# Routing of two mixture-of-experts layers moved, block by block, into the stages around it

## The chip, the cores and the metric

One core of one Trainium2 chip runs the whole kernel as one program. The metric is device time in microseconds (us). PE is TensorE (PEld its weight loads), DVE is VectorE, ACT is ScalarE, POOL is GpSimd, SP is the engine that only issues transfers and waits.

## The reference

Two layers over 4096 tokens (4 batches of 1024) of 256 numbers in float32. Each layer adds an attention and a feed-forward block to its input. The part that matters here is the feed-forward block with 8 experts, of which each token takes 2:

```python
# layer 0 (after a second RMS norm): router, 2 of 8 experts, and a shared expert for all tokens
logits = xf @ Wr.T + expert_bias
rw = softmax(logits); topw, topi = top_k(rw, 2); topw = softmax(topw)
shared = swiglu(xf, sW1, sW2, sW3)
h = silu(einsum('td,efd->etf', xf, eW1)) * einsum('td,efd->etf', xf, eW3)
out = shared + sum over the 2 chosen experts of topw * (h @ eW2)
# layer 1: softmax gate, 2 of 8 experts with ReLU and biases
probs = softmax(x @ gate_w + gate_b); top_s, top_i = top_k(probs, 2); top_s /= sum(top_s)
out = sum over the 2 chosen of top_s * (relu(x @ w1[j] + b1[j]) @ w2[j] + b2[j])
```

## The kernel before

The program is a row of nine stages. Each has its own buffers and semaphores, and ends with a barrier of all engines (`Stage.__exit__`), so nothing of one stage overlaps the next. A tile is 128 tokens; a block is 4 tiles, 512 tokens; there are 8 blocks and 32 tiles.

1. `project0` (L171): layer norm and projections of layer 0, one block at a time. At its start POOL clears the sorted part of the DRAM tensor `xs` with 18 transfers of 512 KB from a cleared buffer (L275 to L279), and waits for them.
2. `attend` (L456): both attentions of layer 0. SP only loads small tiles ahead of need.
3. `route0` (L814): per block, it loads both attention outputs `o`, the input `x` and its norm `xn` (L868 to L874), turns `o` on PE (L892), projects it (L906), adds it on DVE (L960 to L971), norms it to `nx` (L980), stores `nx` to `xs`, turns it and makes the router's logits (L918, L985). One buffer of each kind. `acc`, the running sum, stays in SBUF. POOL meanwhile splits the 9 experts' weights of layer 0 into two float32r parts (two casts L1000 and L1001, two subtractions L1003 and L1004 per expert).
4. `dispatch` d0 (L1010): all 4096 tokens at once, on DVE nearly alone: softmax, the 8 largest and their indices per tile (L1081, L1084), one-hot, a running count over tiles (L1105), counts over partitions by two matmuls with a triangle and with ones (L1061, L1062), the destination row of each token and choice (`pos`) in a list sorted by expert and padded to 128 rows per expert, and the table of the expert of each sorted block of 128 rows (L1123).
5. `moe` e0 (L1127): the shared expert over the 32 tiles as they stand (blocks 0 to 31), then 72 sorted blocks, 104 in all. While the shared blocks run, POOL scatters each loaded tile with 2 indirect transfers into its sorted rows of `xs` (L1229 to L1234). SP loads each block 8 ahead of need (ring of 8, L1183) and stores results (L1189); in its round it loads block n and stores block n-8. PE pipelines four steps in a tick of one block: turn, hidden, turn hidden, output (L1262, L1273, L1284, L1295), reading the expert's number from the table with a register load before two of them.
6. `project1` p1 (L1414): per block POOL gathers the two experts' rows of each token (8 indirect transfers, L1485) and the shared row (L1481), DVE combines them into `acc`, norms, PE turns and projects (L1498 to L1517) for attention and the gate of layer 1. `got` and `own` have one buffer: POOL starts block i+1 when DVE has combined block i.
7. `dispatch` d1, as 4.
8. `moe` e1: 72 sorted blocks. First the 32 tiles are staged and scattered by POOL (64 indirect transfers) while ACT and DVE load and split the weights of all 8 experts; PE waits for all weights (L1243) and SP for all scatters before the first sorted load (L1215 to L1217).
9. `attend1` a1 (L1620): attention of layer 1, the gather of the experts' rows and the output.

The order on each engine is that of the code: an engine whose next instruction waits runs nothing behind it.

Of the kernel before, what the change touches and what calls it, by code (L numbers as in the profile page):

```python
# [38 lines left out]
ROWS = (SORTED + SLOTS_MAX) * P  # L39
RING = 8  # L40
# [111 lines left out]
class Tally:  # L152
# [5 lines left out]
    def step(self, k=1):  # L158
        self.n += k
# [11 lines left out]
def project0(nc, I, scr, ident):  # L171


    with Stage(nc, "pj") as s:
# [55 lines left out]
        zero = s.sb("zero", [P, BT, DIM])  # L230
        zero_ok, zeroed = s.sem("zero_ok"), s.sem("zeroed")
# [224 lines left out]
def attend(nc, scr, ident):  # L456
# [6 lines left out]
    with Stage(nc, "at") as s:  # L463
# [49 lines left out]
        pad = s.sem("pad")  # L513
        CUT = 240
# [34 lines left out]
        def _(e):  # L549
            def load_stacks(bi, g):  # L550
# [14 lines left out]
            with e.Fori(0, BATCH) as bi:  # L565
# [13 lines left out]
                with e.Fori(1, QT) as t:  # L579
                    load_q2(bi * QT + t, 0)  # L580
                    load_q2(bi * QT + t, 1)

# [203 lines left out]
        def _(e):  # L786
            e.sem_inc(pmask, 2 * R)
            e.memset(v[:, :, DIM:], 0.0).then_inc(pad, 1)
# [17 lines left out]

def expert_weights(I, layer, x, ff):
# [6 lines left out]
def route0(nc, I, scr, ident, acc, lg, w1, w2):  # L814


    with Stage(nc, "rt") as s:
        FC = FF0 // P
        wo = [s.sb(f"wo{j}", [P, CH, DIM]) for j in range(2)]
        wr = s.sb("wr", [P, CH, EXPERTS])  # L820
        bo = s.sb("bo", [P, DIM])
        gbias = s.sb("gbias", [P, EXPERTS])
        o = [s.sb(f"o{j}", [P, BT, DIM]) for j in range(2)]
        x = s.sb("x", [P, BT, DIM])
        xn = s.sb("xn", [P, BT, DIM])
        nx = s.sb("nx", [P, BT, DIM])
        sq = s.sb("sq", [P, DIM])
# [5 lines left out]
        g2row = s.sb("g2row", [P, DIM])  # L833
        pT = s.ps("pT", [P, CH, BLK])
        pP = s.ps("pP", [P, 2, BT, DIM])
        pL = s.ps("pL", [P, BT, EXPERTS])
        loaded = s.sem("loaded")
        o_in = s.sem("o_in")
        x_in = s.sem("x_in")
        o_T = s.sem("o_T")  # L840
        nx_T = s.sem("nx_T")
        oT_ok = s.sem("oT_ok")
        proj = s.sem("proj")
        x2_ok = s.sem("x2_ok")
        sq_ok = s.sem("sq_ok")
        var_ok = s.sem("var_ok")
        root_ok = s.sem("root_ok")
        nx_ok = s.sem("nx_ok")
        nxT_ok = s.sem("nxT_ok")
        nx_stored = s.sem("nx_stored")  # L850
        logit = s.sem("logit")
        done = s.sem("done")
        dve = s.sem("dve")
        w_in = [s.sem(f"w_in{j}") for j in range(2)]
        w_hi = s.sem("w_hi")
# [29 lines left out]
        def _(e):  # L885
# [24 lines left out]
            def rest(i, last):  # L910
                if not last:
                    front(i + 1)
# [925 lines left out]
```

## Time and profile before

| | us |
|---|---|
| median of 3 runs | 4033.77 (4030.18 to 4035.52) |
| the profiled execution | 4025.69 |
| its span, first to last instruction | 4023.9 |
| granted TensorE clock, mean | 0.854 |

Busy shares of the span: PE 78%, DVE 73%, POOL 61%, ACT 60%. These are averages over stages of different kinds; what a stage is bound by is read from the rows of that stage.

### The profile page before, as it was taken

What the parts mean: (1) busy time and instruction counts of PE and PEld (TensorE: products, weight loads), DVE (VectorE), ACT (ScalarE), POOL (GpSimd) and SP (SyncE); (2) the same over time, 40 slices, a digit from 0 to 9 for tenths busy, and PEclk for the clock granted to TensorE, in tenths of its full rate; (3) what the DMA queues carried; (4) which work ended last, traced back from release to release, by engine and by line L of the source; (5) the groups of instructions that cost most, each with busy time, mean ns of one, the idle gap of its engine ahead of it and who ended that gap; (6) DMA issues with size and microseconds to landing.
All of it is one profiled execution on the core that took longest, in us unless ns stands there. A gap on an engine that the chain in (4) does not pass through costs nothing. (4 is left out here: it accounts for less than half of the span.)

```text
span 4023.9 us, 81163 instructions
## 1 busy us (share of the span) xinstructions
PE 3123.9 (78%) x22888; PEld 2134.6 (53%) x22889; DVE 2950.9 (73%) x5120; ACT 2426.0 (60%) x4263; POOL 2473.9 (61%) x1402
## 2 busy tenths in 40 slices
PE   6848778888787887878887888757599785099899
PEld 3525445555455554555555555546477553088666
DVE  3449999999999999999999999933433354266444
ACT  2328888888888888888888888823344311122211
POOL 3239989888988898888898988860420141600131
PEclk9967988888888889897888888867799887599999
DMA  5470000130000220000310000053332254622242
GB/s 210 167 138 5 6 9 7 24 71 7 6 9 6 40 56 6 9 7 6 56 40 9 6 6 9 5 165 105 122 112 83 84 186 159 224 70 71 98 146 83
DMA packets 214608, 264.45 MB, mean 66 GB/s; under 512 B 29972, under 2 KB 176660, under 8 KB 213972
## 3 DMA queue, kind: packets, MB, share of 16 engines
q1 hardware_dynamic: 172116, 180.45, 16.2%
q0 software_dynamic: 18048, 54.28, 3.9%
q10 hardware_dynamic: 24064, 25.17, 1.9%
q8 instruction: 175, 2.87, 0.3%
q14 instruction: 205, 1.68, 0.1%
HBM read 144.48 MB, written 115.34 MB: 65 GB/s over the span
## 5 line engine op out<-in xcount | busy, mean ns | idle before, releaser
L799 POOL TENSOR_SCALAR at_w<-at_sb,at_m 128x784 f32<-128x784 f32 x512 | 1148.2, 2243 | 246.1 <-DVE at_m L760 231.3
L618 PE MATMUL at_pT<-ident,at_w 128*128 128x128 f32 x5120 | 845.4, 317 | 324.7 <-ACT at_wT L701 293.1
L618 PEld LDWEIGHTS at_pT<-ident,at_w 128*128 128x128 f32 x5120 | 671.5, 162 | 735.8 <-ACT at_wT L701 511.3
L802 POOL TENSOR_TENSOR at_w<-at_w,at_sb 128x784 f32<-128x784 f32 x512 | 950.0, 1855 | 42.7
L681 ACT ACTIVATE at_sb<-at_pS 128x1024 f32<-128x1024 f32 x640 | 668.6, 1045 | 348.4 <-PE at_pS L606 203.5
L701 ACT ACTIVATE at_wT<-at_pT 128x512 f32<-128x512 f32 x1280 | 704.6, 616 | 6.4 <-PE at_pT L618 6.2
L760 DVE MAX8 at_m<-at_cut 128x8 f32<-128x1024 f32 x512 | 628.8, 1228 | 43.7
L737 DVE MAX8 at_m<-at_sb 128x8 f32<-128x1024 f32 x512 | 620.0, 1211 | 47.5 <-ACT at_sb L681 31.5
L691 ACT ACTIVATE at_w<-at_w,at_negm 128x1024 f32<-128x1024 f32 x512 | 595.8, 1164 | 57.2 <-POOL at_w L802 53.6
L755 DVE MATCH_REPLACE8 at_cut<-at_m,at_sb 128x1024 f32<-128x1024 f32 x512 | 618.2, 1207 | 1.9 <-issue 1.8
L608 PE MATMUL at_pS<-at_k,at_q 96*128 96x512 bf16 x1024 | 348.1, 425 | 64.6 <-issue 35.7
L606 PE MATMUL at_pS<-at_kc,at_q 64*128 64x512 f32 x512 | 363.1, 845 | 23.4 <-DMA at_kc<-scr_kcT 23.4
L1686 POOL DMA_INDIRECT a_got<-scr_ys,pos x64 | 61.0, 953 | 396.1 <-POOLq L57 274.2
L641 PE MATMUL at_pO<-at_wT,at_v 128*32 128x128 f32 x8192 | 294.2, 286 | 1.0 <-issue 1.0
L1273 PE MATMUL e_pH<-w,e_xT 128*128 x1056 | 292.6, 413 | 1.3 <-issue 0.4
L746 DVE SCALAR_TENSOR_TENSOR at_w<-at_sb,at_m 128x240 f32<-128x240 f32 x512 | 250.0, 488 | 0.0
L641 PEld LDWEIGHTS at_pO<-at_wT,at_v 128*32 128x32 f32 x8192 | 220.7, 114 | 52.8 <-issue 51.3
L1295 PE MATMUL e_pY<-w,e_hT 128*128 x1488 | 220.3, 292 | 0.5 <-issue 0.3
L1273 PEld LDWEIGHTS e_pH<-w,e_xT 128*128 128x128 f32 x1056 | 189.9, 190 | 50.3 <-issue 10.1
L1481 POOL DMA_DIRECT2D p_own<-scr_ys x8 | 6.4, 795 | 313.2 <-POOLq L57 248.4
L1233 POOL DMA_INDIRECT scr_xs<-e_xb,pos x128 | 128.0, 1000 | 105.3 <-DMA e_xb<-scr_xs 69.4
L606 PEld LDWEIGHTS at_pS<-at_kc,at_q 64*128 64x128 f32 x512 | 112.9, 243 | 145.4 <-issue 120.4
(212 smaller groups left out, 3961.7 us busy)
## 6 DMA issues: line engine op xcount, KB each, us to landing
e_xb<-scr_xs SPq DMA_DIRECT2D x208, 128.0 KB, 2.1
scr_ys<-e_yb SPq DMA_DIRECT2D x176, 128.0 KB, 1.7
at_q<-scr_qP SPq DMA_DIRECT2D x96, 128.0 KB, 4.9
at_k<-scr_kP SPq DMA_DIRECT2D x96, 128.0 KB, 7.3
scr_xs<-pj_zero POOLq DMA_DIRECT2D x18, 512.0 KB, 13.0
scr_o<-at_o ACTq DMA_DIRECT2D x64, 128.0 KB, 1.8
rt_o<-scr_o SPq DMA_DIRECT2D x16, 512.0 KB, 6.8
e_raw<-in_e_w ACTq DMA_DIRECT2D x16, 512.0 KB, 6.5
```

The costliest lines, as they stand in the source:

```text
L606: m = e.matmul(pS[:, u % 2, keys], q2[rows, blk // 2, :], kc[rows, keys], start=True, stop=True)
L618: m = e.transpose(pT[:, j, (c % 4) * P:(c % 4 + 1) * P], w[:, u % R, c * P:(c + 1) * P], ident[:])
L641: m = e.matmul(out, vals, wT[:, slot, c * P:(c + 1) * P], start=(c == 0), stop=(c == QT - 1), skip_group_check=True)
L681: e.activation(sb[:, u % R, :], pS[:, u % 2, :], ACT.Copy).then_inc(copied, 1)
L691: e.activation(w[:, u % R, :], (sb if dense(u) else w)[:, u % R, :], ACT.Exp, bias=negm[:, u % R:u % R + 1], accum_out=sums[:, u // TU, u ...
L701: e.activation(wT[:, u % RT, j * BANK:(j + 1) * BANK], pT[:, j, :], ACT.Copy).then_inc(pT_free[j], 1)
L737: e.max(m8[:, z, 0:8], sb[:, z, :]).then_inc(dve, 1)
L755: e.match_replace(cut[:], m8[:, z, 0:8], sb[:, z, :], NEG).then_inc(dve, 1)
L760: e.max(m8[:, z, 8:16], cut[:]).then_inc(thr_ok, 1)
L799: e.tensor_scalar(w[:, z, CUT:], sb[:, z, CUT:], m8[:, z, TOPK - 1:TOPK], None, ALU.is_ge).then_inc(pmask, 1)
L802: e.tensor_tensor(w[:, z, CUT:], w[:, z, CUT:], sb[:, z, CUT:], ALU.mult).then_inc(pmask, 1)
L1273: m = e.matmul(pH[j][:], xT[:, j, px, c, :], w1[:, pw, bass.ds(x, 1), c, :].rearrange("p x f -> p (x f)"), start=(i == 0 and c == 0), stop ...
```

## The change

- `dispatch` is gone, twice. A new class `Slots` does its work per block inside `route0` and `project1`: logits on PE, softmax without division, the top 8 and one-hot on DVE (`choose`), the ranks within a block by two matmuls (`rank`), the destination rows (`place`). The count so far is carried in `base`. In the diff below, a line of dots in `choose` stands for 4 max, 4 max-index, a copy and 2 comparisons, in `place` for 4 additions to `base`, an addition, a copy, 2 multiplications and a sum, in the POOL code of e1 for an expert's 2 casts and 2 subtractions, in the PE code of `project1` for the matmuls of the values and of the queries and keys (2 banks in turn).
- Each expert has its own region of 4096 rows in `xs`, so a row is known without the counts of later blocks. `xs` grows from 13312 to 43520 rows. After the last block `table` makes, in about 35 DVE steps, the expert and the first row of each sorted block (`tabx`, `tabr`) and the rows in `ys` (`py0`, `py1`).
- POOL scatters block i (8 indirect transfers) inside `route0` and `project1` as soon as its rows are known. In `route0` it does so between the splits of the experts' weights, in `project1` between the gathers.
- `moe` has no scatter. SP reads each block's row from `tabr` by a register load before its load. In e1 the weights are split by POOL alone, and PE waits per block for its expert's weights alone, in place of all of them.
- `acc` goes through DRAM: stored by `route0` (512 KB per block), loaded by `project1`.
- Buffers of `route0` and `project1` are doubled (tripled for `nx`, `xn` and `acc`), their block loops are unrolled, and DVE's share of `v` in `project1` goes to ACT; its `pP` has 2 banks in place of 4.
- The clearing of `xs` leaves `project0`. `attend` does it: 28 transfers of 1.4 MB on SP, one per query tile of 7 in 8, behind the loads of that tile; SP now waits once, at the stage's start, for POOL's clearing of two small buffers.
- The softmax of the two chosen weights (`cw`) moves to the end of `moe`.

```diff
@@ project0, gpsimd
-            e.memset(zero[:], 0.0).then_inc(zero_ok, 1)
-            e.wait_ge(zero_ok, 1)
-            for j in range(SLOTS_MAX // BT):
-                e.dma_start(tiled(scr["xs"], SORTED // BT + j), zero[:]).then_inc(zeroed, 16)
-            e.wait_ge(zeroed, 16 * (SLOTS_MAX // BT))
@@ attend, sync
+            e.wait_ge(pad, 1)
...
                     load_q2(bi * QT + t, 0)
                     load_q2(bi * QT + t, 1)
+                    at = TOK + (bi * (QT - 1) + t - 1) * (FILL * P)
+                    e.dma_start(scr["xs"][bass.ds(at, FILL * P), :].rearrange("(t p) d -> p t d", p=P),
+                                zero[:].unsqueeze(1).to_broadcast([P, FILL, DIM])).then_inc(zeroed, 16)
@@ class Slots
+    def rank(self, e, i):
...
+        e.wait_ge(self.both_ok, i + 1)
+        both = self.both[:].rearrange("p a x -> p (a x)")
+        e.matmul(self.pR[:, 0, :], self.tri[:], both, start=True, stop=True)
+        e.matmul(self.pR[:, 1, :], self.ones[:], both, start=True, stop=True).then_inc(self.ranked, 1)
+    def exp(self, e, i):
+        e.wait_ge(self.shifted, i + 1)
+        e.activation(self.pr[:], self.d[:], ACT.Exp).then_inc(self.exped, 1)
+    def choose(self, e, step, i):
+        e.wait_ge(self.logit, i + 1)
+        e.tensor_tensor(self.lg[:], self.pL[:], ..., ALU.add).then_inc(self.lg_ok, 1)
...
+        step(e.reduce_max(self.m[:], self.lg[:], AX_X))
+        e.tensor_tensor(self.d[:], self.lg[:], ..., ALU.subtract).then_inc(self.shifted, 1)
+        e.wait_ge(self.exped, i + 1)
+        e.reduce_sum(G["esum"][:, tiles], self.pr[:], AX_X)
...
+        e.tensor_tensor(self.both[:], G["oh"][:, 0, tiles, :], G["oh"][:, 1, tiles, :], ALU.add).then_inc(self.both_ok, 1)
+    def place(self, e, step, i):
+        e.wait_ge(self.ranked, i + 1)
...
+        e.tensor_copy(G["pos"][:, :, tiles], G["posf"][:, :, tiles]).then_inc(self.pos_ok, 1)
+    def scatter(self, e, xs, i, rows):
+        for a in range(BT):
+            for j in range(2):
+                e.indirect_dma_start(xs[:, :], ...pos[:, j, t:t + 1]..., rows[:, a, :], None
+                                     ).then_inc(self.scattered[i % self.ND], 16)
@@ route0, tensor
+            for i in range(BLOCKS):
+                if i + 1 < BLOCKS:
+                    turns(i + 1)
+                if i:
+                    slots.rank(e, i - 1)
+                if i + 1 < BLOCKS:
+                    outputs(i + 1)
+                rest(i)
+            slots.rank(e, BLOCKS - 1)
@@ route0, scalar
+            for i in range(BLOCKS):
+                if i + 1 < BLOCKS:
+                    copy(i + 1)
+                if i:
+                    slots.exp(e, i - 1)
...
+                norm(i)
@@ route0, vector
+            for i in range(BLOCKS):
+                add(i)
+                if i:
+                    slots.choose(e, step, i - 1)
+                norm(i)
+                if i:
+                    slots.place(e, step, i - 1)
+            slots.choose(e, step, BLOCKS - 1)
+            slots.place(e, step, BLOCKS - 1)
+            slots.table(e, step, G["py0"], True)
@@ route0, gpsimd
+            for i in range(BLOCKS):
+                split(i + 1)
+                e.wait_ge(nx_ok, i + 1)
+                e.wait_ge(slots.pos_ok, i + 1)
+                slots.scatter(e, scr["xs"], i, nx[:, i % ND])
+            slots.all_scattered(e)
@@ moe, sync
             def load(r, k):
-                e.wait_ge(turned, r * RING + k + 1)
+                n = r * RING + k
+                row = e.value_load(G["tabr"][0:1, bass.ds(n + first, 1)], min_val=0, max_val=WIDE_ROWS - P)
+                e.wait_ge(turned, n + 1)
                 e.sem_inc(passed, 1)
-                e.dma_start(xb[:, k, :], scr["xs"][rows(r * RING + k), :]).then_inc(x_in[k], 16)
+                e.dma_start(xb[:, k, :], scr["xs"][bass.ds(row, P), :]).then_inc(x_in[k], 16)
...
-            else:
+            for k in range(RING):
+                load(0, k)
+            if not shared:
                 e.dma_start(b1[:], ...).then_inc(bias_in, 16)
                 e.dma_start(b2[:], ...).then_inc(bias_in, 16)
-                for k in range(RING):
-                    stage(0, k)
-                with e.Fori(1, SR) as r:
...
-                all_scattered()
-                for k in range(RING):
-                    load(0, k)
@@ moe, gpsimd (e1)
+            for x in range(EXPERTS):
+                e.wait_ge(w_in[x % 2], 32 * (x // 2 + 1))
...
+                if x + 2 < EXPERTS:
+                    e.wait_ge(w_lo, x + 1)
+                    fetch(x + 2)
@@ moe, tensor
-            if not shared:
-                e.wait_ge(w_lo, EXPERTS)
...
+                if not shared:
+                    e.wait_ge(w_lo, x + 1)
+                    e.sem_inc(passed, 1)
@@ project1, gpsimd
+            gather(0)
+            slots.constants(e)
+            gather(1)
+            for i in range(BLOCKS):
+                if i + 2 < BLOCKS:
+                    gather(i + 2)
+                e.wait_ge(xn_ok, i + 1)
+                e.wait_ge(slots.pos_ok, i + 1)
+                slots.scatter(e, scr["xs"], i, xn[:, i % ND])
+            slots.all_scattered(e)
@@ project1, tensor
+            for i in range(BLOCKS):
+                if i:
+                    slots.rank(e, i - 1)
+                e.wait_ge(xnT_ok, CH * (i + 1))
+                slots.logits(e, i, xnT[:, i % 2], wg)
...
+                if i + 1 < BLOCKS:
+                    turn(i + 1)
...
+            slots.rank(e, BLOCKS - 1)
@@ project1, vector
+            for i in range(1, BLOCKS):
+                combine(i)
+                norm(i)
+                slots.choose(e, step, i - 1)
+                residual(i - 1)
+                slots.place(e, step, i - 1)
```

## Rows read from the trace of the kernel before

**Rows 1.** Busy time by stage: from:to, length, PE, PEld, DVE, ACT, POOL, clock, DMA, GB/s.
```profile
0.00:25.00 25.00, 0.00 (x0) 0.01 (x1) 1.73 (x9) 2.16 (x3) 14.78 (x23) 1.00 0.95 346
...
0.00:234.50 234.50, 163.39 (x608) 98.56 (x609) 95.80 (x249) 64.16 (x155) 65.40 (x55) 0.96 0.53 185
...
234.50:2630.00 2395.50, 1908.76 (x17088) 1218.47 (x17088) 2254.62 (x3424) 1990.05 (x3265) 2090.37 (x1025) 0.84 0.11 21
...
2630.00:2837.00 207.00, 123.19 (x576) 106.89 (x576) 70.24 (x112) 61.11 (x134) 60.97 (x54) 0.70 0.44 140
2837.00:2860.50 23.50, 0.99 (x4) 0.93 (x4) 18.90 (x141) 1.93 (x3) 0.27 (x2) 0.50 0.01 3
2860.50:3197.80 337.30, 306.74 (x1664) 239.91 (x1664) 122.71 (x312) 151.01 (x418) 62.12 (x64) 0.99 0.33 106
3197.80:3388.00 190.20, 133.15 (x448) 90.29 (x448) 88.03 (x214) 30.86 (x62) 67.60 (x72) 0.78 0.55 181
...
3411.30:3783.00 371.70, 262.42 (x1728) 231.92 (x1728) 179.35 (x304) 86.62 (x160) 65.92 (x64) 0.86 0.36 116
```

**Rows 2.** Timeline of the starts of `project0` and `project1`: start, length, instruction, [idle before].
```profile
2.09 13.63 POOL L278 DMA_DIRECT2D scr_xs<-pj_zero  x18 [0.31 <-POOL pj_zero L275]
...
22.82 1.28 ACT L368 ACT_TABLE_LOAD   x1 [22.82 <-DMA ident<-in_ident]
...
3206.84 0.75 DVE L1557 TENSOR_REDUCE p_wm<-p_wv 128x1 f32<-128x256 f32 x2 [13.36 <-DMA p_gbias<-in_gate_b]
```

**Rows 3.** Groups by form in `route0`: count, busy us, mean ns, idle before.
```profile
L906 PE MATMUL rt_pP<-rt_wo,rt_oT 128*128 128x256 f32 x256 | 67.3, 429 | 0.0
...
L892 PE MATMUL rt_pT<-ident,rt_o 128*128 128x128 f32 x128 | 29.7, 409 | 63.5 <-DMA rt_o<-scr_o 54.1 <-ACT rt_oT L930 9.4
...
L1003 POOL TENSOR_TENSOR w<-rt_raw,w 128x1024 fp32r<-128x1024 f32 x9 | 21.2, 2360 | 0.8
...
L1000 POOL CAST w<-rt_raw 128x1024 fp32r<-128x1024 f32 x9 | 9.4, 1046 | 4.2 <-DMA rt_raw<-in_e_w 4.2
```

**Rows 4.** Timeline of `route0`: the logits of block 0 and of block 5.
```profile
2684.62 0.19 DVE L985 TENSOR_TENSOR lg<-rt_pL,rt_gbias 128x32 f32 x1 [6.69 <-PE rt_pL L918]
...
2797.58 0.19 DVE L985 TENSOR_TENSOR lg<-rt_pL,rt_gbias 128x32 f32 x1 [5.32 <-PE rt_pL L918]
```

**Rows 5.** Durations in ns, min/median/max, of two DVE lines with both inputs in SBUF.
```profile
L971 DVE TENSOR_TENSOR acc<-rt_x,rt_xn x8: 1224/1226/2943, 2664.3 to 2825.1; 128x1024 f32 x8
...
L746 DVE SCALAR_TENSOR_TENSOR at_w<-at_sb,at_m x512: 447/457/578, 257.0 to 2611.0; 128x240 f32<-128x240 f32 x171
```

**Rows 6.** Timeline of `dispatch` d0.
```profile
2840.49 2.27 DVE L1081 MAX8 d_m<-d_pr 128x8 f32<-128x8 f32 x32
...
2852.95 0.17 DVE L1109 TENSOR_SCALAR d_nbi<-d_pC 128x8 int32<-128x8 f32 x1 [1.18 <-PE d_pC L1062]
...
2857.28 2.41 DVE L1123 SCALAR_TENSOR_TENSOR d_row<-d_blocks,d_cum,d_row 1x104 f32<-1x104 f32 x7
```

**Rows 7.** Waits of SP for results to store, e0 then e1: us, times, longest.
```profile
SPq L1188 <- ACT e_yb L1349: 187.2, 102, 4.9
SPq L1188 <- DVE e_yb L1405: 170.5, 72, 8.8
```

**Rows 8.** Group of the gathers in `project1`.
```profile
L1485 POOL DMA_INDIRECT p_got<-scr_ys,pos x64 | 61.2, 957 | 19.5 <-issue 19.5
```

**Rows 9.** Timeline of `project1`, one block to the next.
```profile
3249.56 3.60 PE L1517 MATMUL p_pP<-p_xnT,p_wq 128*128 128x512 f32 x8
3250.04 1.23 DVE L1572 TENSOR_TENSOR acc<-acc,p_own 128x1024 f32 x1 [5.18 <-DMA p_got<-scr_ys,pos]
...
3271.22 1.23 DVE L1572 TENSOR_TENSOR acc<-acc,p_own 128x1024 f32 x1 [5.69 <-DMA p_got<-scr_ys,pos]
```

**Rows 10.** Timeline of e1: PE's first sorted block.
```profile
3513.38 0.29 PEld L1262 LDWEIGHTS e_pX<-ident,e_xb 128*128 128x128 f32 x2 [109.64 <-DMA e_xb<-scr_xs]
```

**Rows 11.** Landing of e1's two bias transfers.
```profile
DMA to landing us min/median/max: 8.3/9.8/11.3
```

More of the change, by code:

```diff
@@ L904, in front, with turns, outputs @@
+            def turns(i):
+                e.wait_ge(o_in[i % 2], 32 * (i // 2 + 1))
+                for j in range(2):
+                    turn(o[j][:, i % 2], front_end(i) - 4 + 2 * j)
+            def outputs(i):
+                if i:
+                    e.wait_ge(x2_ok, i)
+                for j in range(2):
+                    e.wait_ge(evac, front_end(i) - 2 + 2 * j)
                     for a in range(BT):
@@ L949, in _ @@
+            slots.exp(e, BLOCKS - 1)
         @b.vector
         def _(e):
[L951 to L962 removed]
+            step = Steps(e, dve)
@@ L994, in fetch, with split @@
                     e.dma_start(raw[:, x % 2], src).then_inc(w_in[x % 2], 16)
-            fetch(0)
-            fetch(1)
-            for x in range(1 + EXPERTS):
+            def split(x):
                 e.wait_ge(w_in[x % 2], 32 * (x // 2 + 1))
@@ L1154, in moe @@
         x_in = [s.sem(f"x_in{k}") for k in range(RING)]
-        scattered = [s.sem(f"scattered{k}") for k in range(RING)]
         turned = s.sem("turned")
@@ new lines, in _, with turn @@
+            gather(0)
+            slots.constants(e)
+            gather(1)
+            for i in range(BLOCKS):
+                if i + 2 < BLOCKS:
+                    gather(i + 2)
[3 more added lines that the diff above has]
+            slots.all_scattered(e)
+        @b.tensor
+        def _(e):
+            e.wait_ge(loaded, 16 * len(consts))
+            e.wait_ge(w_ok, 2 * CH + 4)
+            def turn(i):
+                e.wait_ge(xn_ok, i + 1)
+                for c in range(CH):
+                    if i:
+                        e.wait_ge(xnT_ok, CH * (i - 1) + c + 1)
+                    for a in range(BT):
+                        r = e.transpose(pT[:, c, a * P:(a + 1) * P], xn[:, i % ND, a, c * P:(c + 1) * P], ident[:])
+                    r.then_inc(turned, 1)
+            turn(0)
@@ L1565, in _, with combine @@
                                 ALU.mult).then_inc(w_ok, 1)
-            def layernorm(i):
-                d = Tally(e, dve, i, STEPS)
-                now = acc[:, bass.ds(i * BT, BT), :]
-                one = [acc[:, bass.ds(i * BT + a, 1), :].rearrange("p t d -> p (t d)") for a in range(BT)]
-                e.wait_ge(got_in, 16 * (1 + 2 * BT) * i + 16 * (1 + 2 * BT))
-                e.tensor_tensor(now, now, own[:], ALU.add).then_inc(dve, 1)
-                d.step()
-                d.wait()
+            def combine(i):
+                k, n = i % 2, i % ND
+                e.wait_ge(row_in[k], 32 * (i // 2 + 1))
+                step(e.tensor_tensor(acc[:, n], acc[:, n], own[:, k], ALU.add))
+                e.wait_ge(got_in[k], 32 * BT * (i // 2 + 1))
@@ L1620, in attend1 @@
+            residual(BLOCKS - 1)
+            slots.place(e, step, BLOCKS - 1)
+            slots.table(e, step, G["py1"], False)
 def attend1(nc, scr, pos, cw, out):
```

790 lines of the change are left out of this document (385 added, 405 removed).

## The prediction

> **What bounds the kernel now.** I first read the busy time by stage [rows 1]. A barrier ends every stage, so each is read alone. Three of them have long stretches in which no engine computes: `project0` at its start (0.53 DMA share, 0.95 in the first 25 us), `route0` (PE busy 123 of 207 us) and e1 (PE 262 of 372). The two `dispatch` stages are DVE alone (18.9 of 23.5 us). e0 is PE's (307 of 337). Then the timelines of the starts and of the block loops [rows 2, 4, 9, 10], the groups [rows 3, 8], and SP's waits [rows 7].
>
> **The change, part by part.** The sum is made against the profiled execution, 4025.69 us (span 4023.9). The median of the runs is 8.1 above it, and the forecast is moved up by as much.
>
> *1. Clears leave `project0`: -9.5 us (-12 to -6).* DVE and ACT start at 22.82, when the last of 11 inputs lands [rows 2]; until then DMA is 0.95 busy at 346 GB/s [rows 1], and POOL's 18 clears of 512 KB (9.4 MB, more than those 25 us can carry) lie in the same queues. `project1` has five constants and no clears: its first reduction starts at 3206.84, 9.0 after the stage's start at 3197.8 [rows 1, 2]. For 11 inputs I take 12 to 13.5, so 22.8 - 13.3 = 9.5. The bounds: at best as `project1` and a little (11), at worst transfers at half that rate (17).
>
> *2. The fills in `attend`: +0.5 (0 to +5).* 28 transfers of 1.44 MB, 4.2 us each at 346 GB/s. A query tile lasts 2395.5/32 = 75 us, and DMA is 0.11 busy [rows 1]. The next loads behind a fill are wanted tens of us later, so SP's queue and the wire cover it; without cover it would be 28 x 4.2 = 118. The new wait on SP at the start is for two small clears.
>
> *3. `route0` and d0: -9 (-22 to +15).* d0's 23.5 us go, but its work comes back per block. Before, block 0's logits are at 2684.62 and block 5's at 2797.58: a period of 22.6 [rows 4], in which PE waits 54.1/7 = 7.7 for `o` [rows 3]. The doubled buffer takes that wait. What is late next is the chain from logits to logits, now with routing in it, on DVE and ACT in turn: 4.5 to copy the next turned `o`, 0.5 to 1 still for the load, 1.5 for the exponential with its table load (1.28 in [rows 2]), 1.9 for nine short DVE steps (0.17 to 0.3 each, the max over 32 tiles 2.27 [rows 6], so 0.28 for 4), 1.2 for the ranks on PE, 67.3/8 = 8.4 for the outputs [rows 3], 4 for turn, copy and logits, and 0 to 2 for DVE held up by POOL. That is 22 to 22.5: nothing is gained per block. POOL needs, per block, a split of 2 x 1.05 + 2 x 2.36 = 6.8 [rows 3] and 8 scatters at (61.2 + 19.5)/64 = 1.26, the pitch of `project1`'s gathers [rows 8]: 10.1. 16.9 fits. Block 0's load comes first now, which starts the row about 10 earlier (2675). Six periods of 22.4 and a last one of 14.5, which has no next block in it, end at 2824. Then POOL still owes a scatter, a split and the last scatter: 10.1 + 5.3 + 10.1, less 1 of overlap, plus 2.6 to land: 2852. The stage pair ended at 2860.5. The bounds: -22 if the period falls to 20.5, +15 if each of seven blocks loses 3.4 us more.
>
> POOL's new work stands beside DVE's. L971, both inputs in SBUF, takes 2.94 us in the block in which POOL splits, and 1.22 in the others; but L746, also with two SBUF inputs, takes 447 to 578 ns although POOL is busy 2090 of 2395 us [rows 1, 5]. I take 0 to 2 us a block. The Trainium skill, SBUF — State Buffer, Who interferes with whom, says that a DVE instruction that reads two SBUF inputs and a GpSimd instruction exclude each other on one port; L971 agrees, L746 does not show it. If every short DVE step of the routing waited out a subtraction of POOL, the block would be 5 us longer: that is rival B.
>
> *4. e0: +1 (0 to +5).* Its 64 scatters (62 us of POOL [rows 1]) go, and give nothing: PE is busy 307 of 337, and never waits for them. SP gets a register load per block. SP idles 187.2/102 = 1.8 us a block waiting for results [rows 7], which hides it. The first block pays one (0.6), and the softmax of the weights ends the stage 0.3 later.
>
> *5. `project1` and d1: -5 (-13 to +10).* The period is 3271.22 - 3250.04 = 21.2 [rows 9], made of 9 transfers of POOL at 1.26 = 11.4 [rows 8], 4 to land and 5.8 of combining, one after the other as the buffer is single. Doubled, that loop is cut, but POOL now has 16 indirect transfers a block: 16 x 1.26 = 20.2, and waits for the rows of block i before it issues the next gathers: about 21.7. DVE's loop is as long: xn, turn 1.1, queries and keys 7.0 (twice 3.6 [rows 9], with 2 banks), rank 0.9, place 2.2, combine 7.3, root with a table load 3.3: 21.8. So 22 in place of 21.2, from a start 2 us later (constants), and a tail of rank, place, one scatter (10.1) and landing: it ends near 3406, where d1 ended at 3411.3 [rows 1]. Storing `acc` and loading it again is 1 MB a block, 3 us of wire, hidden in 22. The bounds: a period of 20.9, or one of 24.
>
> *6. e1: -78 (-83 to -65).* Before, PE's first sorted block is at 3513.38, 102.1 after the stage's start at 3411.3, idle for a scattered block [rows 1, 10]: 64 scatters (POOL busy 65.9, with issue gaps some 81) and their landing, one after the other. After, SP issues 8 register loads and loads, 1.4 each = 11.5, then the biases (landing 8.3 to 11.3 [rows 11]): PE's first block comes 21 to 23 after the start. That is 102 - 22 = 80 less. Expert 0's weights land in 9 to 14, by the biases [rows 11] and their size, and are split by POOL in 6.8 [rows 3]: 21 too. POOL needs 8.6 per expert with its gaps, so all eight are ready by 75. By the reference's routing the sorted blocks of layer 1 are 12, 13, 5, 5, 10, 9, 10 and 5 for the eight experts, 69 of 72. At 371.7 - 102 over 72 = 3.7 us a block the shortest expert takes 18, so POOL stays ahead. Waiting once per expert block costs PE 2 (0 to 11, a 0.15 us step per block). SP idles 170.5/72 = 2.4 a block [rows 7] and hides the register load.
>
> SP's register load has no row here. Below it costs nothing, being hidden. Above: SP's round in a block is two issues of 0.8 plus the load, and e0's block lasts 337.3/104 = 3.2 [rows 1], e1's 3.7. I take 0.6 to 1.2 us. The Trainium skill, DMA: Bandwidth & Descriptors, gives about 600 ns as the floor of such a load; by it the round is 2.3 us, still hidden, which no run here has shown yet.
>
> *7. `attend1`:* its code is the same. 0.
>
> Sum: -9.5 + 0.5 - 9 + 1 - 5 - 78 = -100. 4025.7 - 100 = 3926 for the profiled execution, 3934 for the median.
>
> **Rivals.** *A, this sum:* 3934, its own range 3915 to 3955; 0.66. *B, the routing chain is longer:* DVE and POOL get in each other's way and the in-order queues add waits, so that `route0` has a period of 27 and `project1` one of 25: 8 x 4.7 + 8 x 3 = 62, less about 12 of tails that then hide: +50, 3984; 0.14. For it: L971's 2.94. Against: PSUM feeds most steps, and L746. *C, the handovers are better:* the doubled buffers leave POOL as the bound, 20 in `route0` and 20.3 in `project1`: 8 x 2.2 + 8 x 1.5 = 29 less: 3906; 0.14. For it: POOL's 16.9 and 20.2. Against: the chains above. *D, the other side:* SP's register load is long, so SP sets the pace of e0 and e1. The round is 1.66 + v; it is felt from v = 1.6 in e0 and 2.1 in e1, and over 104 + 72 blocks it eats the 100 us at about v = 2.4; with 2.5 the loss is 104 x 0.92 + 72 x 0.41 = 125, so 4059. For it: the load stands ahead of a DMA issue on an in-order engine. Against: PE makes such a load twice a block and is 0.91 busy in e0 [rows 1]; 0.04. *E, the 80 us are not there,* because a transfer, the weights, holds e1's start as long as the scatters did: 4012 at most; 0.02.
>
> **How the numbers follow.** A and C end at 3934 and 3906, B at 3984. The range that leaves out D, E, and the outer parts of B and C is 3900 to 3980. A difference of 0.2%, 8 us, is about what a measurement of this kernel can tell from none. Only D ends above 4042; A, B, C and E are faster by more than that. Faster 0.95, same 0.01, slower 0.04.
>
> **What would show each step.** DVE's first step in `project0` at 12 to 14 (1). PE's waits in `attend` unchanged, no load of `q2` waited for (2). The period of the logits in `route0`, 22.4, and POOL's last scatter some 25 after the last logits (3). PE's idle before an `xb` in e0, and SP's wait for results still above 0 (4, D). The period of the combines in `project1` and whether POOL waits for `pos` or DVE for `got` (5). PE's first sorted block 22 us after e1's start, and no wait of PE for a split later (6). Wrong in A would be a period above 25 in either block loop, or a wait of PE for split weights of several us in e1: its sum assumes that POOL is never late.

## The result, and the profile after

The changed kernel takes 3943.0 us (median of 4 runs, 3941.1 to 3943.7); the kernel before took 4032.0 (median of 4, 4028.6 to 4035.5) beside it. The ratio is 0.978, with a 95% interval of 0.977 to 0.980. The forecast was 3934 with a range of 3900 to 3980, so the sign, the size and the range held. By the spans of the profiled executions it is 3941.2 against 4023.9: 82.7 us less where the sum said 100. Some of that miss is hidden in the median. The forecast was moved up by 8 because the profiled execution of before was 8 faster than its median; that of the changed kernel is as fast as its median, so the sum itself missed by 17, not by 9.

The busy time by stage of the changed kernel, with the columns of [rows 1], in the order `project0`, `attend`, `route0`, e0, `project1`, e1, `attend1`:

```profile
0.00:221.00 221.00, 167.39 (x608) 100.40 (x609) 95.77 (x249) 64.21 (x155) 50.81 (x36) 0.93 0.46 154
221.00:2617.60 2396.60, 1901.85 (x17088) 1213.21 (x17088) 2253.13 (x3424) 1992.04 (x3265) 2090.60 (x1026) 0.84 0.16 37
2617.60:2841.20 223.60, 124.66 (x608) 107.04 (x608) 109.92 (x360) 63.58 (x144) 128.82 (x120) 0.71 0.55 186
2841.20:3178.00 336.80, 307.08 (x1664) 240.14 (x1664) 124.20 (x318) 152.49 (x420) 0.00 (x0) 0.98 0.26 81
3178.00:3391.00 213.00, 124.72 (x480) 83.64 (x480) 116.21 (x478) 57.30 (x90) 127.17 (x130) 0.77 0.62 202
3391.00:3700.00 309.00, 275.06 (x1728) 232.58 (x1728) 161.47 (x292) 70.72 (x144) 65.78 (x48) 0.96 0.30 99
```

Put beside [rows 1], with the two `dispatch` stages added to the stage ahead of each:

| stage | before | after | difference | forecast |
|---|---|---|---|---|
| `project0` | 234.5 | 221.0 | -13.5 | -9.5 |
| `attend` | 2395.5 | 2396.6 | +1.1 | +0.5 |
| `route0` and d0 | 230.5 | 223.6 | -6.9 | -9 |
| e0 | 337.3 | 336.8 | -0.5 | +1 |
| `project1` and d1 | 213.5 | 213.0 | -0.5 | -5 |
| e1 | 371.7 | 309.0 | -62.7 | -78 |

So one stage gives three quarters of the gain. The two stages into which the routing went are about as long as before with their `dispatch`: streaming the routing pays in what it frees (e1's scatters), not where it runs. `attend` has the same compute code in all profiles of this study and lasts 2393 to 2404 us in them, so its +1.1 is no difference.

The starts of `project0` and of e1 in the changed kernel (timeline; start, length, instruction, idle before):

```profile
9.91 1.40 DVE L294 BATCH_NORM_STATS2 pj_st<-pj_x 128x6 f32<-128x256 f32 x4 [9.79 <-DMA ident<-in_ident]
...
3397.71 0.69 PE L1343 MATMUL e_pX<-ident,e_xb 128*128 128x128 f32 x2 [25.31 <-DMA e_xb<-scr_xs]
...
3413.34 2.92 PE L1357 MATMUL e_pH<-w,e_xT 128*128 x6 [12.64 <-DVE e_xT L1442]
```

DVE's first step is at 9.9, where it was at 23.14 (the 22.82 of [rows 2] is ACT's). In e1 PE turns its first block 6.7 us after the stage's start (102 before, [rows 10]), and then stands 12.6 for DVE, which has its wait for the biases ahead of all else. So work begins 22.3 us after the start, as forecast. The gain that e1 did not give is behind that point. It is seen in the starts of DVE's last step in a block, block 20 and block 68 of 72, first of the kernel before, then of the changed one:

```profile
3596.51 0.42 DVE L1405 TENSOR_TENSOR e_yb<-e_pY,e_b 128x256 f32<-128x256 f32 x1 [0.31 <-PE e_pY L1295]
...
3772.66 0.42 DVE L1405 TENSOR_TENSOR e_yb<-e_pY,e_b 128x256 f32<-128x256 f32 x1 [0.30 <-PE e_pY L1295]
```

```profile
3501.38 0.43 DVE L1472 TENSOR_TENSOR e_yb<-e_pY,e_b 128x256 f32<-128x256 f32 x1 [0.30 <-PE e_pY L1379]
...
3690.23 0.42 DVE L1472 TENSOR_TENSOR e_yb<-e_pY,e_b 128x256 f32<-128x256 f32 x1 [0.30 <-PE e_pY L1379]
```

176.15/48 = 3.67 us a block before, 188.85/48 = 3.93 after. PE's matmuls in it are of the same lengths (mean 289 ns at the output and 409 at the hidden product in both), the granted clock is 1.00 in both stretches, and POOL does nothing in either. PE has one more wait in each block (L1350, L1351).

The logits of blocks 0, 6 and 7 in `route0`, which answer to [rows 4]:

```profile
2662.74 0.19 DVE L887 TENSOR_TENSOR rt_g_lg<-rt_g_pL,rt_g_bias 128x32 f32<-128x32 f32 x1
...
2794.96 0.19 DVE L887 TENSOR_TENSOR rt_g_lg<-rt_g_pL,rt_g_bias 128x32 f32<-128x32 f32 x1 [1.14 <-PE rt_g_pL L861]
...
2810.25 0.19 DVE L887 TENSOR_TENSOR rt_g_lg<-rt_g_pL,rt_g_bias 128x32 f32<-128x32 f32 x1 [4.58 <-PE rt_g_pL L861]
```

A period of 132.2/6 = 22.0 and a last one of 15.3 (forecast 22.4 and 14.5), the first 45 us after the stage's start, as forecast. What PE waits for in this stage is now the routing, by the view of its waits (us, times, longest):

```profile
PE rt_g_pR L872 <- DVE rt_g_both L904: 38.9, 8, 6.5
...
PE rt_pT L1080 <- DMA rt_o<-scr_o: 2.4, 1, 2.4
```

Of the 54.1 us of waiting for `o` [rows 3], 22.75 were block 0's, at the start of the stage. The changed kernel has that start too: 24.7 us, put down to the transfer of `tri`. The other six waits, 31.4 us, have become one of 2.4, and 38.9 of waiting for DVE's choice stand in their place.

### The profile page after: what moved, and what is told of

Read it like the earlier page. It is cut to its first block and busy times, and to the rows that moved or that the text cites. A ratio compares the mean times of both kernels' runs of the same rounds, so it can differ in the third digit from the quotient of the medians.

```text
span 3941.2 us, 81715 instructions
## 1 busy us (share of the span) xinstructions
PE 3124.8 (79%) x22944; PEld 2123.5 (54%) x22945; DVE 2963.3 (75%) x5345; ACT 2438.9 (62%) x4282; POOL 2523.9 (64%) x1424
## 5 line engine op out<-in xcount | busy, mean ns | idle before, releaser
L1357 PE MATMUL e_pH<-w,e_xT 128*128 x1056 | 294.1, 414 | 19.9 <-DVE e_xT L1442 12.6
L1577 POOL DMA_INDIRECT p_got<-scr_ys,py x64 | 62.6, 978 | 366.9 <-POOLq L60 347.9
L1802 POOL DMA_INDIRECT a_got<-scr_ys,py x64 | 60.8, 949 | 359.1 <-POOLq L60 237.4
L645 PEld LDWEIGHTS at_pO<-at_wT,at_v 128*32 128x32 f32 x8192 | 218.4, 113 | 60.6 <-issue 59.2
L1379 PEld LDWEIGHTS e_pY<-w,e_hT 128*128 128x128 f32 x1488 | 188.1, 190 | 2.5 <-issue 1.1
```

Of the source, the lines that this page charges most:

```text
L645: m = e.matmul(out, vals, wT[:, slot, c * P:(c + 1) * P], start=(c == 0), stop=(c == QT - 1), skip_group_check=True)
L1357: m = e.matmul(pH[j][:], xT[:, j, px, c, :], w1[:, pw, bass.ds(x, 1), c, :].rearrange("p x f -> p (x f)"), start=(i == 0 and c == 0), stop ...
```

## The experiments

Each is the changed kernel with one edit (two in `route_reordered`, three in `route_o_ahead`, four sets in `four_edits`), and is compared with its span of 3941.2 us and its stages; where a start is moved, the place is given from the stage's start. All but the last were run once. `attend` alone differs by some 10 us from one profiled execution to the next, so what is read is the stage that the edit is in: from SP's first transfer of it to that of the next stage.

**1. e1 waits once for all weights** (`e1_all_weights`)

```diff
@@ moe, tensor
+            if not shared:
+                e.wait_ge(w_lo, EXPERTS)
...
-                if not shared:
-                    e.wait_ge(w_lo, x + 1)
-                    e.sem_inc(passed, 1)
```

> PE waits once for the split weights of all eight experts at the start of e1, not per block. Theory W (the wait per block on a computed number is what made e1's blocks longer, 3.86 us against 3.6 of before): the period of a regular block falls by 0.2 to 0.25 us to about 3.6, over 71 blocks -14 to -17; the first hidden matmul comes when POOL has split the last expert, some 51 us later than in the changed kernel; in sum the span is 33 to 38 us longer. Rival S (SP's register load, or POOL's splits beside DVE, made the blocks longer): the period stays at 3.85 and the span is about 51 us longer.

Span 3974.5, +33.3. The first hidden product comes 73 us after the stage's start in place of 22, and the blocks are short again:

```profile
3548.50 0.42 DVE L1471 TENSOR_TENSOR e_yb<-e_pY,e_b 128x256 f32<-128x256 f32 x1 [0.30 <-PE e_pY L1378]
...
3724.68 0.43 DVE L1471 TENSOR_TENSOR e_yb<-e_pY,e_b 128x256 f32<-128x256 f32 x1 [0.31 <-PE e_pY L1378]
```

176.18/48 = 3.67 us, to 0.01 what it was before the change, though SP still makes its register load in each block. (The expectation's 3.86 and 3.6 are nearer the median block, 3.85 and 3.59; the means have the longer blocks in them that come once in eight.) Theory W holds, rival S falls. Waiting per block won 51 us at the start and lost 0.26 x 71 = 19 behind it: e1 is 32.4 longer in this run.

**2. The same number in every block** (`const_wait`)

```diff
-                    e.wait_ge(w_lo, x + 1)
+                    e.wait_ge(w_lo, EXPERTS)
```

> e1's PE waits in every block for the same number, all eight experts split, and so starts as late as in e1_all_weights. Theory W1 (the price is that of one more wait and increment in each block): the period is 3.8 to 3.86 and the stage some 17 us longer than in e1_all_weights. Theory W2 (the price is that of a number made from a register): the period is 3.6 as in e1_all_weights.

Blocks 20 and 68 are 183.8 us apart: 3.83 us a block on the mean, and 3.73 for the median block, of which the expectation speaks. That is between the two, and e1 is 9.8 longer than in `e1_all_weights` where theory W1 wanted 17. Of the 0.26, 0.16 is the wait and the increment as such, 0.10 the number worked out from a register. Both theories hold a part; neither alone.

**3. The per-block wait in the first two rounds only** (`peeled_wait`)

```diff
@@ moe, tensor, e1
+                for r in range(2):
+                    for k in range(RING):
+                        tick(r, k, "open")
+                e.wait_ge(w_lo, EXPERTS)
+                with e.Fori(2, NR) as r:
+                    for k in range(RING):
+                        tick(r, k, "loop")
```

Only in the "open" ticks does `hidden` wait for `w_lo, x + 1`.

> e1's PE waits per block on the expert's number in the first two rounds of 8 blocks only, then once for all eight, before the loop. Theory W (the wait and the increment behind it, both in every block, cost 0.25 us a block, even when satisfied): the first 16 blocks keep their period of 3.86, the last 56 fall to 3.6; the one wait for all eight comes at about 80 us and finds them split at 74; the span is 12 to 15 us shorter. Rival (the longer block came from POOL's splits, over after some 20 blocks): no change in the later blocks, the span within 3 us.

e1 lasts 291.6 us in place of 309.0: 17.4 less, where 12 to 15 were expected. From block 20 to 68 it is 177.0/48 = 3.69. The first 16 blocks, which kept the wait, are faster too (59.2 us against 63.5), which the expectation did not have. Their ticks are now all written out, where in the changed kernel the first 8 are and the rest are a loop. DVE's last step of blocks 4 and 12 lies on both sides of that border, first in the changed kernel, then in this one:

```profile
3437.51 0.42 DVE L1472 TENSOR_TENSOR e_yb<-e_pY,e_b 128x256 f32<-128x256 f32 x1 [0.22 <-PE e_pY L1379]
...
3469.52 0.43 DVE L1472 TENSOR_TENSOR e_yb<-e_pY,e_b 128x256 f32<-128x256 f32 x1 [0.30 <-PE e_pY L1379]
```

```profile
3437.49 0.42 DVE L1492 TENSOR_TENSOR e_yb<-e_pY,e_b 128x256 f32<-128x256 f32 x1 [0.21 <-PE e_pY L1379]
...
3466.67 0.42 DVE L1492 TENSOR_TENSOR e_yb<-e_pY,e_b 128x256 f32<-128x256 f32 x1 [0.30 <-PE e_pY L1379]
```

Blocks 4 to 12 take 32.0 us as a loop with the wait, 29.2 written out with the same wait, and 29.6 as a loop without it (`e1_all_weights`). So writing the ticks out gives back as much as the wait costs. Blocks 0 to 4, written out in all three, take 14.7 with the wait (both kernels above) and 13.9 without it, but POOL splits weights beside them only in the first two. The 0.26 us a block is therefore measured in the loop alone; whether it is the wait or the rest of a tick that is cheaper when written out, no run parts.

**4. SP's register load twice** (`row_load_twice`)

```diff
@@ moe, sync, load
                 row = e.value_load(G["tabr"][0:1, bass.ds(n + first, 1)], ...)
+                row = e.value_load(G["tabr"][0:1, bass.ds(n + first, 1)], ...)
```

> SP loads the row of each block from the table twice. Theory of the prediction (SP's register load is hidden in its idle time of about 2 us a block): e0 and e1 keep their block periods to 0.02 us; the starts of e0 and e1 are longer by the extra loads before the first eight transfers, of which one load (about 1 us) lies on the path of the first block in each, and the last of the 8 (up to 8 us) delays the biases in e1; the span is 2 to 10 us longer. Rival S (SP sets or shares the pace of e1's blocks): 0.3 to 1 us more on each of 72 blocks, 20 to 70 us longer.

e0 lasts 336.5 (336.8 with one), e1 312.0 (309.0), the span is 3939.9 (2 to 10 longer was expected; `attend` is 2.9 shorter in this run). The 3 us of e1 lie ahead of its first hidden product; from block 20 to 68 it keeps its 3.93 us a block. SP's wait for results in e0, first in the changed kernel, then with the second load:

```profile
SPq L1280 <- ACT e_yb L1418: 122.1, 104, 2.7
```

```profile
SPq L1281 <- ACT e_yb L1419: 62.3, 85, 2.7
```

Before the change it was 187.2 [rows 7]. In 96 of the 104 blocks SP makes its load in the loop, so the first one took 65.1/96 = 0.68 us a block out of SP's idle time, and the second 59.8/96 = 0.62. The first is no clean difference, as the kernel before also had SP wait for scatters in e0. From the issue of a store to that of the next load, a stretch in which SP seldom waits, the median in e0's loop is 0.68 us before (in the sorted blocks), 1.34 with one register load and 1.89 with two: 0.66 and 0.55 more. The stage did not change. So the price left open in the forecast is 0.55 to 0.68 us, and rival D is far off: it needed 2.4. The Trainium skill, DMA: Bandwidth & Descriptors, has about 600 ns as the floor of such a load; this case's 0.55 to 0.68 lies around that.

**5. The biases on ACT's queue, and between the weights** (`bias_on_act`, `bias_after_first`)

```diff
@@ moe, sync, e1
-                e.dma_start(b1[:], ...).then_inc(bias_in, 16)
-                e.dma_start(b2[:], ...).then_inc(bias_in, 16)
@@ bias_on_act: the same two lines first in moe, scalar
@@ bias_after_first: moe, gpsimd
             fetch(0)
+            e.dma_start(b1[:], ...).then_inc(bias_in, 16)
+            e.dma_start(b2[:], ...).then_inc(bias_in, 16)
             fetch(1)
```

> ACT issues e1's two bias transfers at the start of the stage, before SP's 8 loads are through. Theory B (DVE stands at its wait for the biases when PE's first turned block is long there): the first hidden matmul waits for POOL's split of expert 0 instead, 15.4 us after the stage's start in place of 23; the span is 6 to 8 us shorter. Rival: another transfer or POOL is as late, and it is 0 to 2 us.

e1 lasts 306.9, 2.1 less, where 6 to 8 were expected: the rival. The stall moved. In this run the weights of expert 0 came 6 us later, since the 3 MB of biases were asked for ahead of them:

```profile
3405.49 1.04 POOL L1307 CAST w<-e_raw 128x1024 fp32r<-128x1024 f32 x1 [10.51 <-DMA e_raw<-in_e_w]
...
3412.63 2.92 PE L1354 MATMUL e_pH<-w,e_xT 128*128 x6 [6.25 <-POOL w L1311]
```

> POOL issues e1's two bias transfers between the weights of expert 0 and those of expert 1. Theory (the biases are 3 MB of broadcast on one wire with the weights, so what is asked for first lands first; with the biases on ACT's queue the weights of expert 0 landed 6 us later): expert 0's weights land as in the changed kernel, its split ends 15 to 16 us after the stage's start, the biases land by then, and the first hidden matmul comes 6 to 8 us earlier than in the changed kernel; the span is 5 to 8 us shorter. Rival (the wire is full with all that is asked for at the start, in whatever order): 0 to 3 us.

e1 lasts 302.6, 6.4 less. POOL waits 2.9 us for the first weights (4.5 in the changed kernel, 10.5 above), DVE has the biases soon behind, and the first hidden product comes 5.7 us earlier in the stage:

```profile
3394.81 1.04 POOL L1309 CAST w<-e_raw 128x1024 fp32r<-128x1024 f32 x1 [2.94 <-DMA e_raw<-in_e_w]
...
3403.86 2.92 PE L1356 MATMUL e_pH<-w,e_xT 128*128 x6 [4.98 <-DVE e_xT L1441]
```

In these three kernels (the changed one and the two runs) whichever of the two was asked for first, expert 0's weights or the biases, was there first, though each kernel issues the biases from another engine.

**6. The clears back in `project0`** (`clears_back`)

```diff
@@ project0, gpsimd
+            e.memset(zero[:], 0.0).then_inc(zero_ok, 1)
+            e.wait_ge(zero_ok, 1)
+            for j in range(SLOTS_MAX // BT):
+                e.dma_start(tiled(scr["xs"], SORTED // BT + j), zero[:]).then_inc(zeroed, 16)
+            e.wait_ge(zeroed, 16 * (SLOTS_MAX // BT))
```

> POOL clears the old sorted part of xs at the start of project0 again (18 transfers), beside all else of the changed kernel. Theory (the transfers share the wire and the queues with the inputs, and nothing more): DVE's first step is back at 22.8 from 9.9, and the stage is 13 to 14 us longer. Rival (part of the 14 us that project0 gained came from POOL's queue or from later blocks): DVE's first step returns, but the stage grows by 10 or less, or by more than 15.

```profile
22.43 1.41 DVE L301 BATCH_NORM_STATS2 pj_st<-pj_x 128x6 f32<-128x256 f32 x4 [22.32 <-DMA ident<-in_ident]
```

DVE's first step is 12.5 us later, and `project0` 12.9 longer (SP's first transfer of `attend` at 234.86, 222.00 without). The span is 3950.7. So 12.9 of the 13.5 us of `project0` are that late start. The other 0.6 is in the start as well: DVE's first step was at 23.14 before the change and is at 22.43 here.

**7. No scatters** (`no_scatter`)

```diff
@@ Slots.scatter
-                e.indirect_dma_start(xs[:, :], ..., rows[:, a, :], None).then_inc(self.scattered[i % self.ND], 16)
+        e.sem_inc(self.scattered[i % self.ND], 32 * BT)
```

> The changed kernel without its 128 scatters in route0 and project1 (the experts then work on rows of zeros; the output is not the reference's), all else in place. Theory A (the chain over DVE, ACT and PE sets the pace of both loops, POOL's scatters fit beside it): the periods of the logits stay within 0.7 us of 21.1 in route0 and 21.3 in project1, and only the tails go: 10 to 18 us less in route0, 8 to 14 in project1. Rival C (POOL sets the pace): the period of project1 falls below 19.5, and its stage by 20 or more.

`route0` lasts 200.3 (23.3 less), `project1` 195.7 (17.3 less), both more than the expected 10 to 18 and 8 to 14. The period over six blocks is (2794.59 - 2668.62)/6 = 21.0 in `route0`, against 22.0, and (3320.64 - 3195.05)/6 = 20.9 in `project1`, against 22.9. The 21.1 and 21.3 of the expectation are means over all seven intervals, the last of which is short; they become 19.7 and 19.7. So POOL's scatters cost 1 us a block in `route0` and 2 in `project1`, more than theory A's 0.7. Rival C's figures for `project1`, a mean under 19.5 and a stage 20 us shorter, are missed by little. With half of POOL's transfers gone the loop still takes 20.9, so another chain is nearly as long as POOL's row there. The rest is at the end of the stages, above all in `route0`, where the stretch behind the last logits, with POOL's last scatters and their landing, is 14 of the 23 us. In `route0` the 1 us a block is seen on DVE: taken together, its steps that last over 0.3 us longer than the shortest of their kind lose 11.6 us in the changed kernel, and 0.6 in this run.

**8. The rank behind the output projections** (`route_reordered`, `route_o_ahead`)

```diff
@@ route0, tensor
-                if i:
-                    slots.rank(e, i - 1)
                 if i + 1 < BLOCKS:
                     outputs(i + 1)
+                if i:
+                    slots.rank(e, i - 1)
@@ route0, vector
+            add(0)
             for i in range(BLOCKS):
-                add(i)
                 if i:
                     slots.choose(e, step, i - 1)
                 norm(i)
+                if i + 1 < BLOCKS:
+                    add(i + 1)
                 if i:
                     slots.place(e, step, i - 1)
@@ route0, sync: route_o_ahead only
             for i in range(BLOCKS):
+                if i + 2 < BLOCKS:
+                    load_o(i + 2)
                 e.wait_ge(acc_ok, i + 1)
```

> In route0 PE ranks block i-1 behind the output projections of block i+1 in place of ahead of them, and DVE adds block i+1 before it places block i-1. Theory R (the chain from the logits through exp, choose and rank to the output projections sets the period of 21.1): the period falls to 17.5 to 19, where POOL's 17 per block is near; the stage is 14 to 24 us shorter. Rival P (POOL's scatters and splits, or the loads, set it): the period stays above 20.5, the stage is less than 5 us shorter.

`route0` lasts 235.2, 11.6 longer, with a period of (2796.98 - 2657.87)/6 = 23.2: neither theory. PE waits for the load of `o` again:

```profile
PE rt_pT L1080 <- DMA rt_o<-scr_o: 20.7, 6, 5.0
```

SP asked for `o` of block i+2 behind its wait for `nx` of block i, and that came later in the new order; ACT's exp stands behind its copies of that `o`, so DVE waited 48.8 us for exp (26.7 in the changed kernel).

> As route_reordered, but SP asks for the attention outputs o of block i+2 as soon as PE has turned those of block i, ahead of its waits for acc and nx of the block. Theory Q (route_reordered was slower as the load of o stood in SP's row behind a wait for nx that now came later, so PE's turning waited 3.9 us for it, and exp stood behind ACT's copies of it): PE no longer waits for o, DVE's wait for exp falls from 9 to 3 to 5 us, the period falls to 17.5 to 19.5, the stage is 12 to 24 us shorter than in the changed kernel. Rival (the new order is slow of itself, by DVE's longer row between exp and place): the period stays above 21.

`route0` lasts 206.4, 17.2 less than in the changed kernel, with a period of (2759.64 - 2663.62)/6 = 16.0, under the expected 17.5; DVE's wait for exp is 16.3. Theory Q holds, and with it R: the chain through the routing was the pace of `route0`, and not POOL, which has the same work in both. What POOL waits for says the same, first in the changed kernel, then in this one:

```profile
POOL scr_xs L959 <- DVE pos L922: 58.1, 7, 35.4
```

```profile
POOL scr_xs L959 <- DVE pos L922: 39.0, 1, 39.0
```

Before the edit POOL stands for the rows of nearly every block; after it, for those of block 0 alone, and POOL is what `route0` is bound by. The last two intervals of the logits are 18.5 and 18.2 us, so 16.0 is in part a lead that PE and DVE take over POOL. Whether the earlier load of `o` gains anything without the new order was not run.

**9. The rank earlier in `project1`** (`p1_rank_mid`)

```diff
@@ project1, tensor
-                if i:
-                    slots.rank(e, i - 1)
...
                     r.then_inc(proj, 1)
+                    if k == 1:
+                        slots.rank(e, i)
-            slots.rank(e, BLOCKS - 1)
```

> In project1 PE ranks block i behind two of its four query and key products in place of behind all. Theory R (place, and with it the next combine, waits 7 us for a rank that stands in PE's row behind those products): DVE's wait there falls from 6 to 7 us to 2 to 4; the period of 21.3 to 22.3 falls by 1 to 2 us, down to POOL's 16 transfers of 1.27 = 20.3; the stage is 6 to 14 us shorter. Rival P (POOL sets the period already): within 3 us.

`project1` lasts 202.1, 10.9 less. DVE's waits in the two kernels (groups: busy, mean ns, idle before), first the changed kernel, then this one:

```profile
L1691 DVE SCALAR_TENSOR_TENSOR p_acc<-p_got,cw,p_acc 128x256 f32<-128x256 f32 x64 | 26.8, 481 | 12.5 <-DMA p_got<-scr_ys,py 12.0
...
L913 DVE TENSOR_TENSOR p_g_base<-p_g_base,p_g_pR 128x8 f32<-128x8 f32 x32 | 5.2, 162 | 49.8 <-PE p_g_pR L873 49.0
```

```profile
L1690 DVE SCALAR_TENSOR_TENSOR p_acc<-p_got,cw,p_acc 128x256 f32<-128x256 f32 x64 | 26.8, 481 | 29.9 <-DMA p_got<-scr_ys,py 29.5
...
L913 DVE TENSOR_TENSOR p_g_base<-p_g_base,p_g_pR 128x8 f32<-128x8 f32 x32 | 5.2, 162 | 16.4 <-PE p_g_pR L873 15.6
```

49.0 us of waiting for ranks fell to 15.6, and half of what that freed is now spent waiting for POOL's gathers: both bounds of the forecast lie close together here. The stage is 10.9 shorter where 6 to 14 were expected, and the period is 21.6 in place of 22.9.

**10. Four edits together** (`four_edits`: those of `peeled_wait`, `bias_after_first`, `route_o_ahead` and `p1_rank_mid`)

> The edits of bias_after_first, peeled_wait, route_o_ahead and p1_rank_mid together. They lie in three stages parted by barriers, and the two of e1 act at its start and in its later blocks: if they add up, 6 + 17 + 17 + 11 = 51 us less than the changed kernel's 3943, so 3892 us, a ratio to the kernel before of 0.965 to 0.966. With the biases earlier PE reaches its one wait for all eight experts earlier too (block 15 at 70 us in place of 78, the last split at 77), which may take 3 to 8 us back: 3892 to 3900.

3901.2 us (median of 5 runs, 3898.9 to 3905.4), a ratio to the kernel before of 0.969, interval 0.967 to 0.970: 42 us below the changed kernel's median (38.9 by the spans), 9 short of the sum of 51, and just above the expected 3892 to 3900. The profiled execution had a long `attend` (2400.1). The stage of `route0` is 206.4, `project1` 204.9, e1 293.7 (from its first transfer to the next stage's). In e1 the two edits meet. PE is at its one wait for all eight experts sooner, and POOL's splits start no sooner, so it stands there:

```profile
3445.23 0.66 PE L1351 MATMUL e_pX<-ident,e_xb 128*128 128x128 f32 x2 [7.89 <-issue]
```

7.9 us, at the upper end of the 3 to 8 expected for it; POOL's last subtraction ends at 3443.99. `project1` gives 8.1 us here where it gave 10.9 alone; no run says why.

## Why the prediction was right, and where it was off

*The likeliest case (A) is what happened:* the measured 3943 lies in its range, and the gain is where the sum has it, in e1, whose scatters are gone from its head, with the two routing loops at about the same pace. That it missed the median by 9 only is luck in part: the sum was off by 17, and the 8 added for the slow profiled execution of before made up half of it. The 17 are these: `project0` -4.0, `attend` +0.6, `route0` +2.1, e0 -1.5, `project1` +4.5, e1 +15.3.

*Term 1, -9.5, was -13.5, outside its bounds.* The mechanism was right (run 6). The size was wrong in "for 11 inputs I take 12 to 13.5": the start of `project1`, 9.0 with five constants, has loads of 512 KB and POOL's gathers beside it, and was read as the price of the constants alone. Eleven inputs with no clears beside them landed at 9.9.

*Term 2* held. In `attend` SP's two largest waits for PE are 1881 and 102 us where they were 1895 and 107: the 28 fills were issued out of idle time.

*Term 3, -9, was -6.9.* First logits (45 us after the start) and period (22.0 for 22.4) came as worked out; the 2 us are at the end, 31 behind the last logits where the forecast had 28. Two steps of the working do not stand. "54.1/7 = 7.7" shares the first wait, 22.75 at the stage's start, among the blocks; inside the loop it was 5.2 a block. And the chain's terms, with the 0 to 2 for POOL, add up to 22.0 to 24.5, not to 22.5. That the saved wait for `o` would only be replaced is seen in PE's 38.9 us for DVE's choice, and shown by run 8: with the chain cut open the period is 16.0. The 0 to 2 us for POOL's port is seen too, in single steps. This is DVE's cast beside POOL's subtraction in the changed kernel:

```profile
2818.26 2.19 DVE L932 CAST rt_g_nb<-rt_g_nbi 128x8 f32<-128x8 int32 x1
```

```profile
2818.07 2.35 POOL L1204 TENSOR_TENSOR w<-rt_raw,w 128x1024 fp32r<-128x1024 f32 x1
```

2.19 us for 8 elements a partition, ending as POOL's instruction ends; the same cast takes 0.17 in `project1`, where POOL has no such work. The Trainium skill, SBUF — State Buffer, Who interferes with whom, has a cast among the DVE operations that can take the port pair shared with GpSimd, and then one of the two blocks for the other's whole instruction; this row agrees. The rule on two SBUF inputs, which the prediction cites, fits L971's 2.94 us [rows 5], but not L746: in the kernel before, each of its 22 instructions between 1000 and 1100 us lies wholly inside a POOL instruction of 2.24 us that reads SBUF, and none takes over 0.56 (both its inputs are the same buffer). With 11.6/8 = 1.5 us a block (run 7) the effect is inside the forecast's 0 to 2. Rival B had the right mechanism and too large a price.

*Term 4* held: -0.5 for +1. SP's register load is 0.63 us and hidden (run 4); D falls.

*Term 5, -5, was -0.5.* The period was said to be 22 and is (3349.87 - 3212.41)/6 = 22.9. The forecast took DVE's chain (21.8) and POOL's (21.7) as two bounds of which the larger counts. The traces show that they are linked: DVE's wait for gathers comes in every second block (5.0, 2.9 and 4.1 us in the changed kernel, 9.6, 11.3 and 8.6 in run 9). Those gathers stand in POOL's row behind the scatters, which themselves wait for DVE's `pos`. The intervals alternate, 21 to 22 and 24 to 25 us.

*Term 6, -78, was -62.7, and here is the step that failed.* "Waiting once per expert block costs PE 2 (0 to 11)": it costs 19. The start was right to a us, no wait of PE for a split came later, and SP hid its load. But PE is the pace of e1 by then, and in its loop the wait costs time even when it is satisfied: 0.16 for the wait and the increment behind it, 0.10 for the number from a register, 71 times (runs 1 and 2). The forecast gave it 2 us in all, on an engine that has no idle time in this stage to cover it. Why it costs several times what its rows show stays open; run 3 shows that writing the ticks out gives as much back.

*Rival C* would have needed POOL as the pace of the loops. In `route0` it is not (runs 7 and 8); the period of 20 that the rival gives there is not POOL's 16.9 either. In `project1` it is half right: run 7 takes 2 us a block off, but leaves 20.9. *Rival E* falls with PE's first block 6.7 us after e1's start.

## What to carry to other kernels

Where an engine is the pace of a loop, a satisfied wait is not free: here it is 0.26 us in a block of 3.7. Use fine waits for as long as what they wait for is under way, then wait once and run a loop without them. Where a handover is doubled and the period stays, look for the next chain in the order written on each engine, and follow it through the queue engines too: `route_reordered` was slower only because a load stood behind an unrelated wait on SP. And when work is moved out of a stage, the stage that it leaves gains by its own late start, which can be read beforehand; the stage that it enters can come out even.

## What the runs showed of the hardware

In e1's loop a satisfied semaphore wait with an increment behind it cost PE 0.16 us a block, and a wait on a number worked out from a register 0.10 more, though the trace gives the semaphore instruction 51 ns and the register instruction 32; eight blocks written out with the same wait took 29.2 us, as a loop 32.0. A register load from SBUF costs SP 0.55 to 0.68 us in all, of which its own row shows 0.27. Three MB of transfers that were asked for 0.5 us ahead of 1 MB of weights made these land 6 us later. A cast of 8 elements a partition took 2.19 us beside a subtraction of POOL, but 22 DVE instructions that read one SBUF buffer as both inputs, inside POOL instructions that read SBUF, took 0.56 at most.
